# Top-k attention: masks moved to GpSimd, two tiles of the next head searched early, value products in triples

**Trace summary.** The page is one execution under the profiler, slowest core; times in us unless marked ns, Lnnn a source line. Parts: engine busy times, 40 slices in busy tenths (PEclk is TensorE's granted clock), DMA queues, the critical chain, the costliest instruction groups (busy, mean ns, idle before and its releaser), DMA issues. The chain is left out here.

```text
span 15275.7 us, 168511 instructions
## 1 busy us (share of the span) xinstructions
PE 9184.6 (60%) x45105; PEld 5601.9 (37%) x45105; DVE 9937.2 (65%) x26418; ACT 6379.0 (42%) x10785; POOL 2181.3 (14%) x2048
## 2 busy tenths in 40 slices
PE   4555577747676576777677766767662222259920
PEld 4455455523332233333333333333331222237710
DVE  7888344468888888888888888888883111111123
ACT  0000111247675576777677765767650101011100
POOL 2322111100000000000000000000003445520057
PEclk9999755556666666666666666666665555555555
DMA  2111000000000000000000000000001111111123
GB/s 76 33 33 28 18 20 19 19 13 14 10 12 10 9 13 10 13 12 14 10 14 12 13 11 10 13 11 13 10 9 22 36 30 31 31 28 32 32 52 57
DMA packets 777821, 324.57 MB, mean 21 GB/s; under 512 B 685411, under 2 KB 728995, under 8 KB 774149
## 3 DMA queue, kind: packets, MB, share of 16 engines
q1 hardware_dynamic: 716294, 264.13, 8.0%
q0 software_dynamic: 60928, 54.71, 1.8%
HBM read 208.63 MB, written 113.22 MB: 21 GB/s over the span
## 5 line engine op out<-in xcount | busy, mean ns | idle before, releaser
L1021 PE MATMUL a_psO<-a_pT,a_v 122*32 122x366 f32 x6912 | 2101.4, 645 | 624.7 <-ACT a_oT L1080 621.5
L1083 ACT ACTIVATE a_junk<-a_s,a_aim 122x1097 bf16<-122x1097 f32 x1152 | 1397.9, 1214 | 1675.8 <-DVE a_s L1207 1675.8
L1075 ACT ACTIVATE a_pT<-a_psT 122x732 f32<-122x732 f32 (+1 forms) x1920 | 1368.9, 713 | 1101.2 <-PE a_psT L1007 1094.6
L1207 DVE TENSOR_SCALAR_CACHE_REDUCE a_s<-a_psS 122x512 f32<-122x512 f32 (+1 forms) x2304 | 1596.7, 724 | 215.2 <-DVE a_flag L1265 135.3
L1145 DVE MAX8 a_near<-a_below 122x8 f32<-122x274 f32 (+1 forms) x4608 | 1699.0, 429 | 13.2
L1138 DVE SCALAR_TENSOR_TENSOR a_below<-a_s,a_te,a_signs 122x1097 f32<-122x1097 f32 x1152 | 1547.7, 1353 | 234.9 <-remote 234.3
L1004 PE MATMUL a_psT<-a_qt,a_kt 74*122 74x366 bf16 x3456 | 1533.5, 444 | 158.1 <-issue 152.7
L1007 PEld LDWEIGHTS a_psT<-a_weigh,a_drops 122*122 122x122 bf16 x10368 | 1502.9, 182 | 173.8
L982 PE MATMUL a_psS<-a_k,a_q 72*122 72x512 bf16 x1152 | 669.2, 581 | 1414.0 <-DVE a_s L1207 1369.1
L1007 PE MATMUL a_psT<-a_weigh,a_drops 122*122 122x122 bf16 x10368 | 1467.2, 265 | 0.0
L1083 ACT ACTIVATE a_signs<-a_s,a_te 122x1097 bf16<-122x1097 f32 x1152 | 1389.4, 1209 | 1.9 <-DVE a_te L1132 1.9
(11 more groups left out here) (343 smaller groups left out, 14718.4 us busy)
## 6 DMA issues: line engine op xcount, KB each, us to landing
r_bc<-pr SPq DMA_DIRECT2D x16, 1372.0 KB, 7.0
a_k<-kT SPq DMA_DIRECT2D x384, 51.5 KB
a_q<-qT SPq DMA_DIRECT2D x384, 51.5 KB
a_kt<-kT SPq DMA_DIRECT2D x384, 51.5 KB
a_qt<-qT SPq DMA_DIRECT2D x384, 51.5 KB
xbuf<-zero SPq DMA_DIRECT2D x10, 1568.0 KB, 18.4
e_xg<-xbuf SPq DMA_DIRECT2D x160, 98.0 KB
ybuf<-e_yg SPq DMA_DIRECT2D x160, 98.0 KB
```

Source lines behind the costliest of these rows:

```text
L1021: mm = pe.matmul(psO[g * VC:(g + 1) * VC, 0:CW], vh[q][:, u, :], pT[j % RING][:, x, :], start=u < CHUNKS, stop=u >= QT - CHUNKS)
L1075: act.activation(pT[j % RING][:, 0:w, :], psT[(q + j) % 2][:, 0:w, 0:CW], ACT.Exp).then_inc(exped, 1)
L1083: act.activation(out[:, :], s_[:, t, :], ACT.Sign, bias=at[:, t:t + 1], scale=-1.0, accum_out=total[:, t:t + 1]).then_inc(counted[r], 1)
L1207: dve.tensor_scalar(sc[o][:, t, a:b], psS[0:QP, a:b], 1.0, None, ALU.mult, ALU.max, accum_out=peaks[:, i, t:t + 1]).then_inc(evacuated, 1)
```

**Starting point.**

| What | Before |
|---|---|
| Time, median of 3 runs (lowest to highest) | 15256.68 us (15253.23 to 15258.12) |
| The profiled execution: its time, its span | 15277.45 us, 15275.7 us |
| VectorE (DVE) busy | 9937.2 us (65%) |
| TensorE (PE) busy | 9184.6 us (60%) |
| ScalarE (ACT) busy | 6379.0 us (42%) |
| GpSimd (POOL) busy | 2181.3 us (14%) |
| Mean granted TensorE clock | 0.651 of full speed |

**Task.**

```python
attn = jnp.einsum('bhqd,bhkd->bhqk', q, k) * SCALE
top_k = Mn // 8
kth = jax.lax.top_k(attn, top_k)[0][..., -1:]
attn = jnp.where(attn >= kth, attn, -jnp.inf)
attn = jax.nn.softmax(attn, axis=-1)
x_attn = jnp.einsum('bhqk,bhkd->bhqd', attn, v)
```

**Change tried.** The nine masks of a head are computed by GpSimd after the search has picked the thresholds; VectorE waits for the mask of a tile before it evacuates over it. Between the search and the reading of the flag VectorE runs "window" and "nearest" for the first two tiles of the next head. The sum over the tiles' flags is put beside them before the TensorE sum, so one copy brings all of them. The value products go out as three groups of three instead of four pairs and a single, with four buffers of exponentials instead of three, and the exponentials are spread over part of the third counting loop. The repair loop alternates between two buffers instead of copying back.

```diff
-RING = 3
+RING = 4
+TRIPLES = QT // CHUNKS
+SPENT = [1, 2, 2, 3, 3]
+READY = {1: 0, 2: 1, 4: 2}
-LATE_SLOTS = 2
-EARLY = 3
+LATE_SLOTS = 3
+LEAD = 2
+EXP_SPAN = 20
...
+            def values(h, q, c, g):
+
+                last = max(u // 2 for u in range(CHUNKS * g, CHUNKS * (g + 1)))
+                if g == 0:
+                    wait(pe, o_out, CHUNKS * h + c)
+                wait(pe, exped, SLOTS * h + PER * c + last + 1)
+                apart(pe, k)
+                for u in range(CHUNKS * g, CHUNKS * (g + 1)):
+                    at = (u % CHUNKS) * VC
+                    mm = pe.matmul(psO[at:at + VC, 0:CW], vh[q][:, u, :], pT[(PER * c + u // 2) % RING][:, u % 2, :],
+                                   start=g == 0, stop=g == TRIPLES - 1)
+                mm.then_inc(valued, 1)
+
+            def slot(h, q, j):
+
                 c, m = divmod(j, PER)
...
+                if j + 2 < SLOTS:
+                    fill(h, q, j + 2)
+                if m in READY:
+                    values(h, q, c, READY[m])
...
-                for n in range(2 * QT):
-                    while last and i < SLOTS and i * 2 * QT <= n * SLOTS:
+                for n in range(3 * QT):
+                    while last and i < SLOTS and i * EXP_SPAN <= n * SLOTS:
...
+        @block.gpsimd
+        def _(pool):
+            def step(s, p, old, last, late, now, ahead):
+                if late:
+                    l, o = s - 1, 1 - p
+                    wait(pool, found, l + 1)
+                    for t in range(QT):
+                        if t % CT == 0:
+                            wait(pool, filled, SLOTS * (l - 1) + PER * (t // CT + 1))
+                            apart(pool, k)
+                        pool.tensor_scalar(drops[t][:, 0:MN], sc[o][:, t, :], te[o][:, t:t + 1], kth[:, t:t + 1],
+                                           ALU.subtract, ALU.is_lt).then_inc(masked, 1)
...
                 link.then(dve.tensor_reduce(kth[:, :], pick[:, :, :], AX, ALU.add))
+                dve.sem_inc(found, 1)
...
-                dve.tensor_tensor(bad[:, :], odder, k.pad[:, :], ALU.mult).then_inc(flagged, 1)
...
+                link.then(dve.tensor_tensor(bad[:, 0:QT], odder, k.pad[:, :], ALU.mult))
+                dve.tensor_reduce(bad[:, QT:QT + 1], bad[:, 0:QT], AX, ALU.add).then_inc(flagged, 1)
...
-                link.then(dve.tensor_copy(below[0][:, :], sc[o][:, t, :]))
...
-                with dve.Fori(0, (TOPK - 1) // WIN):
-                    link.then(dve.max(cand[:, t, 0:WIN], below[0][:, :]))
-                    link.then(dve.match_replace(below[1][:, :], cand[:, t, 0:WIN], below[0][:, :], -FMAX))
-                    link.then(dve.tensor_copy(below[0][:, :], below[1][:, :]))
...
+                with dve.Fori(0, ((TOPK - 1) // WIN - 1) // 2):
+                    for i in range(2):
+                        link.then(dve.max(cand[:, t, 0:WIN], turn[i]))
+                        link.then(dve.match_replace(turn[1 - i], cand[:, t, 0:WIN], turn[i], -FMAX))
...
             def evacuate(s, o, t):
+                wait(dve, masked, QT * (s - 1) + t + 1)
...
-                for t in range(QT):
+                    window(l, o, LEAD)
+                for t in range(LEAD, QT):
...
+                if now:
+                    for t in range(LEAD):
+                        window(s, p, t)
+                    for t in range(LEAD):
+                        nearest(t, LEAD - 1 if t == 0 else 0)
                 if late:
-                    for t in range(EARLY):
-                        link.after(mask_tile(l, o, t), 9)
                     wait(dve, flag_sum, s)
...
+                    dve.tensor_copy(flag[:, :], psS[0:1, FLAG_AT:FLAG_AT + QT + 1]).then_inc(flagged, 1)
...
+                    dve.sem_inc(settled, 1)
                 for t in range(QT):
                     if ahead:
                         if t == QT - 1:
                             move(s + 1, o, 0, 0)
                         evacuate(s, o, t)
-                    if late and t + EARLY < QT:
-                        mask_tile(l, o, t + EARLY).then_inc(masked, 1)
```

More of the change, by code:

```diff
@@ L899, in attend @@
         tmp = sb("a_tmp", [QP, 6, QT])
-        bad = sb("a_bad", [QP, QT])
+        bad = sb("a_bad", [QP, QT + 1])
         flag = sb("a_flag", [1, 1 + QT], I32)
-        anybad = sb("a_anybad", [1, 1])
         rows = sb("a_rows", [QP, QT])
@@ L907, in attend @@
         psO = ps("a_psO", [128, 512])
-        (scored, evacuated, aimed, windowed, flagged, flag_sum, masked, filled, exped, valued, o_out,
+        (scored, evacuated, aimed, windowed, found, flagged, flag_sum, settled, masked, filled, exped, valued, o_out,
          folded, normed, peaked, peak_turned, peak_cut, peak_stored, o_stored) = (sem("a_" + x) for x in (
-             "scored", "evacuated", "aimed", "windowed", "flagged", "flag_sum", "masked", "filled",
+             "scored", "evacuated", "aimed", "windowed", "found", "flagged", "flag_sum", "settled", "masked", "filled",
              "exped", "valued", "o_out", "folded", "normed", "peaked", "peak_turned", "peak_cut", "peak_stored",
@@ L956, in step @@
                     operands(s, qt[p], kt[p], t_in[p])
-                    wait(sp, valued, SLOTS * (s - 1))
+                    wait(sp, valued, CHUNKS * TRIPLES * (s - 1))
                     sp.dma_start(vh[p][:, :, 0:HD], d.v[bass.ds(s, 1), :, :].rearrange("h p (t c) -> (h p) t c", c=HD)).then_inc(t_in[p], 16)
@@ L997, in fill @@
                     pe.wait_ge(t_in[q], 8 * (2 * PARTS + 2) * (h - q + 2))
+                    pe.wait_ge(settled, h + 1)
                 if j % PER == 0:
@@ L1009, in fill @@
                 mm.then_inc(filled, 1)
-            def values(h, q, j):
-                n = SLOTS * h + j
-                c, m = divmod(j, PER)
[L1015 to L1023, removed]
+            def values(h, q, c, g):
[10 more added lines that the diff above has]
+            def slot(h, q, j):
+                c, m = divmod(j, PER)
+                if j + 2 < SLOTS:
+                    fill(h, q, j + 2)
+                if m in READY:
+                    values(h, q, c, READY[m])
             def turn_back(s):
@@ L1050, in step @@
                     if last:
-                        values(s - 2, p, i)
-                        if i + 2 < SLOTS:
-                            fill(s - 2, p, i + 2)
+                        slot(s - 2, p, i)
                 if late:
@@ L1056, in step @@
                     apart(pe, k)
-                    pe.matmul(psS[0:1, FLAG_AT:FLAG_AT + QT], k.ones[0:QP, 0:1], bad[:, :], start=True,
+                    pe.matmul(psS[0:1, FLAG_AT:FLAG_AT + QT + 1], k.ones[0:QP, 0:1], bad[:, :], start=True,
                               stop=True).then_inc(flag_sum, 1)
+                if last:
+                    slot(s - 2, p, SLOTS - LATE_SLOTS)
                 for t in range(QT):
@@ L1061, in step @@
                         score(s, o, t, now, late)
-                    if last and t < LATE_SLOTS:
-                        values(s - 2, p, SLOTS - LATE_SLOTS + t)
+                    if last and 0 < t < LATE_SLOTS:
+                        slot(s - 2, p, SLOTS - LATE_SLOTS + t)
             pe.wait_ge(k.started, 2)
@@ L1072, in exponentials @@
                 w = len(PAIRS[j % PER])
-                wait(act, valued, n - RING + 1)
+                back = j - RING if j >= RING else max(x for x in range(SLOTS) if x % RING == j % RING) - SLOTS
+                wait(act, valued, CHUNKS * TRIPLES * h + TRIPLES * (back // PER) + SPENT[back % PER])
                 wait(act, filled, n + 1)
@@ L1078, in take_out @@
                 wait(act, folded, h)
-                wait(act, valued, SLOTS * h + PER * (c + 1))
+                wait(act, valued, TRIPLES * (CHUNKS * h + c + 1))
                 act.activation(oT[c][:, :], psO[0:CHUNKS * VC, 0:CW], ACT.Copy).then_inc(o_out, 1)
@@ L1103, in step @@
                         count(1, junk[1][t % 2], sc[p], t, te[p], sums[1])
-                    elif now:
+                    elif QT <= n < 2 * QT and now:
                         if t in (0, FIRST_TILES):
@@ L1108, in step @@
                         count(2, signs[t], sc[p], t, te[p], last_sums[p])
-                for t in range(QT):
-                    if ahead:
+                    elif n >= 2 * QT and ahead:
                         if t == 0:
@@ L1118, in _ @@
             steps(act, step)
+        @block.gpsimd
[10 more added lines that the diff above has]
+                                           ALU.subtract, ALU.is_lt).then_inc(masked, 1)
+            pool.wait_ge(k.started, 2)
+            steps(pool, step)
         @block.vector
@@ L1135, in window @@
             def window(l, o, t):
+                if t == 0:
+                    wait(dve, aimed, 5 * l + 5)
                 wait(dve, counted[2], QT * l + t + 1)
@@ L1140, in window, with nearest @@
                 link.n += 1
-            def nearest(t):
```

(64 more changed lines are left out.)

**Predicted.** VectorE was taken to bound the attention. From 15,257 us, 1,000 us off its chain and 162 us of repair copies were subtracted and 380 us of waits added: about 14,480 us, range 14,000 to 15,000.

**Effect.** Run time went up by 6.9%.

The changed kernel took 16308.6 us (median of 8 runs, 16303.5 to 16315.89), the kernel before 15257.4 us beside it (15249.44 to 15274.29): a ratio of 1.0688, 95% interval 1.0677 to 1.07. The change costs 1,051 us.

The account below looks back on a forecast made before the run.

Parts of the forecast that it names:

- a mask on GpSimd should take between 1.0 us and 2.2 us: Attention masks moved to GpSimd: 1.0 us from half the cast's time, 2.2 us from half a two-input operation's; nine take 9 to 20 us.
- have the windows and the evacuations to hide behind: A head's nine GpSimd masks, 9 to 20 us, were to run while VectorE does windows and evacuations.
- about three masks' length: Allowance per head for VectorE waiting on GpSimd or a TensorE become the next limit: some 3 us, 380 us in all.
- The forecast's way to a slower kernel: GpSimd and VectorE stop each other: small operations and windows wait out 2.2 us masks, near 16,000 us; chance of slower 0.10.
- the wait for the flag: VectorE's flag wait, 306.7 us over 128 heads, 2.4 us each, was to be covered by the next head's first two tiles.
- the bare evacuations: Nine evacuations without masks between them: 14.4 us a head where 17.1 us stood, saving about 2.7 us.
- the repair: The repair loop was to lose its 221 copies, saving 162 us.
- is not the bound but comes close: TensorE, shortened by the triples, was said not to bound the attention but to come close at the low clock.

**Why the prediction was wrong.**

The main cause of the measured outcome is the mask's length on GpSimd. Nine masks of 4.12 us follow the threshold one after another, 37 us a head; each evacuation must wait for the mask that reads the scores it overwrites, and so the chain of a head's step became threshold, nine masks, last evacuation: 29.0 + 37.0 + 1.6 us, with 0.4 us between, 68.0 us. The loop holds two heads, and in the kernel before a step took 60.4 us across the loop's end, as this one does, and 55.7 us within it, where the changed kernel took 65.1 us. VectorE waited 1464.6 us for masks ahead of evacuations and 390.5 us in the repairs. With the masks alone put back on VectorE the kernel took 15171.58 us, 0.9975 of the kernel before; with a mask of one operation, 1.02 us shorter, it gained 1,169 us on the changed kernel, which is 9 times 128 times that.

- **The step that failed: "a mask on GpSimd should take between 1.0 us and 2.2 us".** It was worked out from a cast (2.01 us for 2,196 columns) and an operation on two tensors (4.34 us). A compare and subtract with two scalars is neither, and 1,097 columns took 4.12 us, about four times what the cast's pace gives. The term that the forecast turned on rested on the pace of another operation, and the bounds drawn from these two rows were no bounds. In the Trainium skill, "GPSIMD Engine Reference", section "Engine selection", one-input elementwise operations are called roughly line-rate on GpSimd. The runs here agree for the cast and for two multiplications by constants (1.1 us); one comparison took 3.07 us and the mask 4.12 us.
- **That the masks "have the windows and the evacuations to hide behind" was reckoned for 20 us at most.** From the threshold to the next peak 23.7 us stood before; 37 us of masks cannot hide there, and each microsecond more per mask is nine per head.
- **Some 3 us a head, "about three masks' length", was allowed for VectorE's waits; it was too little even for a short mask.** Three masks are 3 us only at the lower end of the forecast's own 1.0 to 2.2 us. With GpSimd's masks replaced by two multiplications by constants of 1.1 us, which leave out the cut, the kernel took 15163.51 us, not 14,480 us, so a mask inside the forecast's bounds would not have brought the forecast about: VectorE's two-input operations waited out masks, 0.17 us becoming 1.03 us, and VectorE stood 3.7 us instead of 1.2 us before the first evacuation. The Trainium skill, "SBUF — State Buffer", section "Who interferes with whom", calls the pair of ports that GpSimd and VectorE share an exclusive lock, which a VectorE instruction with two SBUF inputs and a GpSimd one that reads SBUF contend for. The short masks agree with a lock held for a whole instruction; the long ones do not, for beside a mask of 4.1 us a small operation took 0.97 us and the windows lost nothing.
- **The forecast's way to a slower kernel came near the size by luck, with the wrong mechanism.** Near 16,000 us was named for GpSimd and VectorE stopping each other with masks of 2.2 us. In the changed kernel that cost 0.8 us a head (one small operation, 0.97 us for 0.17 us); the loss came by the plain data wait.
- **Right: the wait for the flag.** It fell from 306.7 us to 0.4 us. It was not all won: with the masks on GpSimd VectorE then stood 3.6 to 3.9 us between the flag and the first evacuation, for nothing that the profile shows, against 1.2 us before. While the masks pace the tiles this costs nothing, since the fifth evacuation waits for its mask all the same; once they are short it does. Its cause stays open.
- **Mis-sized: the bare evacuations.** Forecast were 14.4 us a head, measured 15.75 us (with the masks back on VectorE, and with short ones). VectorE waits 1.2 us for TensorE in one place, where value products now stand between two score tiles, and up to 0.3 us before some of the halves.
- **Right, but given back: the repair.** Its copies, 162 us, went; in the changed kernel the 13 repairs first wait for nine masks, 390.5 us.
- **Half right: TensorE "is not the bound but comes close".** The masks bound the changed kernel, and TensorE's busy time fell by 348 us. But with the masks alone put back on VectorE the evacuations waited 307 us for TensorE's scores, where it was 24 us before. The mean granted clock in the attention (3,300 to 11,100 us) was 0.66 of full speed before, 0.57 in the changed kernel and 0.58 with the masks put back (0.5 is 1.2 GHz, the lower of its two levels), and the first score product of a tile took 0.65 us where it took 0.58 us; why the clock fell no run shows. All that is not the masks is worth 39 us together: the repairs got cheaper, while a step without one grew from 55.7 to 56.7 us within the loop, although the wait for the flag was gone.

**What to carry to other kernels.**

Before work moves to an idle engine, price it there by a row of the same operation with the same kinds of operands; where there is none, measure one, since the cast's pace said nothing of the mask's (four times longer). Then ask what comes to wait on it: here a mask that had cost VectorE 0.85 us became nine of 4.12 us in a row between the threshold and the next head's scores, and an idle engine off the path became the path. An engine that must free a buffer is on the path of whoever refills it, and its price counts once per buffer, not once per kernel. And a price inside the bounds is not enough: masks of 1.1 us lengthened VectorE's own operations and brought little.

**What the runs showed of the hardware.**

GpSimd's operation with scalars on 122x1097 (f32 in, bf16 out) took 3.0 to 3.1 us with one operation and 3.9 to 4.1 us with two, with constants as with per-partition scalars; two multiplications by constants took 1.1 us, less than one alone (3.0 us). A cast of 2,196 columns on 64 partitions took 2.0 us in another stage.

Short GpSimd operations disturbed VectorE more than long ones. Beside masks of 1.1 us three small two-input operations of VectorE took 1.03 us each, a copy 0.94 us, and two windows 4.40 us; beside masks of 4.1 us one of the former took 0.97 us and the others 0.17 to 0.21 us, and two windows 2.63 us, as with GpSimd idle. In the timeline of the changed kernel that operation was held until about 1.1 us after the first mask's start at 7043.15 (it ended at 7044.46, with 0.17 us of its own), and the next two-input operation ran freely while that mask went on:

```profile
7043.42 1.04 DVE L1208 TENSOR_TENSOR a_tmp<-a_tmp 122x9 f32<-122x9 f32 x1
7044.49 0.17 DVE L1209 TENSOR_TENSOR a_bad<-a_tmp,pad 122x9 f32<-122x9 f32 x1
```

A mask of 4.1 us thus seems to hold up a two-input operation of VectorE for only its first 1.1 us; this is read from the timeline and was not tested by itself.
